# Routing tables for three, five, seven and eight eighths of the tokens, eight result buffers, and larger groups of sends

### What is the reference?

```python
x = x + conv_attention(group_norm(x))
t = to_tokens(x)
t = t + axial_attention(layer_norm(t))
flat = layer_norm(t).reshape(-1, 64)
probs = softmax(flat @ router_w.T)                 # 8 experts
topk_probs, topk_idx = top_k(probs, 2)
gates = topk_probs / (sum(topk_probs) + 1e-9)
h = silu(flat @ w1[e].T) * (flat @ w3[e].T)        # hidden size 682, for each chosen e
out = sum(gates[e] * (h @ w2[e].T))                # over the two chosen experts
t = t + out
```

### What was edited?

There are four tables, for 3, 5, 7 and 8 eighths, in place of three for 4, 6 and 8; they serve tiles 0 to 4, 5 to 12, 13 to 20, and 21 to 38 (before: 0 to 8, 9 to 16, and 17 to 38). The results, gates and numbers have 8 buffers each, for 4, and the loop is of eight tiles, for four. Four eighths are sent ahead of the first scatter, with one wait to four sends; the eighths 4 to 7 are sent in three pieces each, of six, six and four sends with one wait at the end, one piece ahead of each of the first 12 scatters.

```diff
+TABLES = (3, 5, 7, PAIRS)
...
-    return (4, 6, PAIRS)[table]
+    return TABLES[table]
+
+
+def sure_tiles(table):
+
+    return 2 * chunks_in_table(table) * PAIR * P // SLOT - EXPERTS + 1
 
 
 def table_of(k):
 
-    return 0 if k <= 2 * chunks_in_table(0) * PAIR * P // SLOT - EXPERTS else 1 if k <= 2 * chunks_in_table(1) * PAIR * P // SLOT - EXPERTS else 2
+    return next(t for t in range(len(TABLES)) if k < sure_tiles(t) or t == len(TABLES) - 1)
...
         x = [tmp(f"ex_x{i}", [P, R, C + ROW]) for i in range(4)]
-        ex_gate = [tmp(f"ex_gate{i}", [P, R]) for i in range(4)]
-        ex_id = [tmp(f"ex_id{i}", [P, R], I32) for i in range(4)]
+        OUTS = 8
+        ex_gate = [tmp(f"ex_gate{i}", [P, R]) for i in range(OUTS)]
+        ex_id = [tmp(f"ex_id{i}", [P, R], I32) for i in range(OUTS)]
...
-        out = [tmp(f"ex_out{i}", [P, R, C]) for i in range(4)]
+        out = [tmp(f"ex_out{i}", [P, R, C]) for i in range(OUTS)]
...
-        ROUNDS = (TOK * 2 // SLOT - 1 - EARLY) // 4
+        ROUNDS = (TOK * 2 // SLOT - 1 - EARLY) // OUTS
...
             for k in range(EARLY):
-                body(k, k % 4, k // 4)
+                body(k, k % OUTS, k // OUTS)
             if tables is not None:
-                eng.wait_ge(tables, 3)
-            with eng.Fori(EARLY // 4, EARLY // 4 + ROUNDS) as i:
-                for u in range(4):
-                    body(4 * i + u, u, i)
-            for k in range(EARLY + 4 * ROUNDS, FTILES):
-                body(k, k % 4, k // 4)
+                eng.wait_ge(tables, 4)
+            with eng.Fori(EARLY // OUTS, EARLY // OUTS + ROUNDS) as i:
+                for u in range(OUTS):
+                    body(OUTS * i + u, u, i)
+            for k in range(EARLY + OUTS * ROUNDS, FTILES):
+                body(k, k % OUTS, k // OUTS)
...
-                def send(m, first, last):
+                def send(m, first, last, at_once):
                     if first == 0:
                         eng.wait_ge(slots_n, m + 1)
                         eng.wait_ge(rows_n, m + 1)
...
                             tile = m * PAIR + t
                             eng.indirect_dma_start(s.slot_x[:, :], bass.IndirectOffsetOnAxis(slot[:, k, tile:tile + 1], 0),
                                                    rows[m % RING][:, k, t, :], None).then_inc(sent[m], 16)
-                        eng.wait_ge(sent[m], 16 * 2 * (t + 1))
+                        if (t + 1 - first) % at_once == 0 or t == last - 1:
+                            eng.wait_ge(sent[m], 16 * 2 * (t + 1))
 
                 def scatter(k):
                     eng.wait_ge(oc_n, k + 1)
                     for j in range(R):
-                        eng.indirect_dma_start(s.chosen_out[:, :], bass.IndirectOffsetOnAxis(ex_id[k % 4][:, j:j + 1].bitcast(U32), 0),
-                                               out[k % 4][:, j, :], None, bounds_check=2 * TOK - 1, oob_is_err=False).then_inc(added[k % 4], 16)
+                        eng.indirect_dma_start(s.chosen_out[:, :], bass.IndirectOffsetOnAxis(ex_id[k % OUTS][:, j:j + 1].bitcast(U32), 0),
+                                               out[k % OUTS][:, j, :], None, bounds_check=2 * TOK - 1, oob_is_err=False).then_inc(added[k % OUTS], 16)
 
                 eng.wait_ge(s.blank_n, 16)
-                for m in range(5):
-                    send(m, 0, PAIR)
+                send(0, 0, PAIR, 2)
+                send(1, 0, PAIR, 2)
+                send(2, 0, 4, 2)
+                send(2, 4, PAIR, 2)
+                send(3, 0, PAIR, 2)
                 for k in range(FTILES):
+                    m, piece = 4 + k // 3, k % 3
+                    if m < PAIRS:
+                        send(m, (0, 3, 6)[piece], (3, 6, PAIR)[piece], 3)
                     scatter(k)
-                    if k < 12:
-                        send(5 + k // 4, k % 4 * 2, k % 4 * 2 + 2)
-                for i in range(4):
-                    eng.wait_ge(added[i], adds(len(range(i, FTILES, 4))))
+                for i in range(OUTS):
+                    eng.wait_ge(added[i], adds(len(range(i, FTILES, OUTS))))
...
                 def weights(k, par):
-                    known = owner[0] if not sym(k) and k < FIRST else owner[2]
+                    if not sym(k) and k <= EARLY:
+                        eng.wait_ge(tab_n, table_of(k) + 1)
+                    known = owner[table_of(k) if not sym(k) and k <= EARLY else 3]
...
+                def count_rows(t):
+                    mine.then(eng.scalar_tensor_tensor(count[:, :], base[:, :], 0.0, first_slot[:, :], ALU.add, ALU.subtract))
+
                 def count_full(t):
                     now, last = t % 2, 1 - t % 2
-                    mine.then(eng.scalar_tensor_tensor(count[:, :], base[:, :], 0.0, first_slot[:, :], ALU.add, ALU.subtract))
...
                     for t in range(2):
                         if chunk(g, 4) is not None and chunk(g, 4) + 1 == chunks_in_table(t):
+                            count_rows(t)
                             count_full(t)
                             list_full(t)
                             keep_table(t)
...
-                def keep(k, buf, quarter):
-                    if sym(k) or k >= 4:
-                        eng.wait_ge(added[buf], adds(quarter))
+                def keep(k, ring, eights):
+                    buf, quarter = ring % 4, 2 * eights + ring // 4
+                    if sym(k) or k >= OUTS:
+                        eng.wait_ge(added[ring], adds(eights))
                     eng.wait_ge(x_in[buf], 32 * (quarter + 1))
-                    eng.tensor_copy(ex_gate[buf][:, :], x[buf][:, :, 2 * C])
-                    eng.tensor_copy(ex_id[buf][:, :], x[buf][:, :, 2 * C + 1]).then_inc(gate_n, 1)
-
-                def result(k, buf):
+                    eng.tensor_copy(ex_gate[ring][:, :], x[buf][:, :, 2 * C])
+                    eng.tensor_copy(ex_id[ring][:, :], x[buf][:, :, 2 * C + 1]).then_inc(gate_n, 1)
...
                 def routing_beside(k, c):
                     if (k, c) == (0, 1):
                         slots(PAST - 1)
+                        count_rows(2)
                     if (k, c) == (0, 4):
                         first_choice(PAST)
                     if (k, c) == (1, 1):
...
                         scaled(PAST)
                     if (k, c) == (4, 1):
                         count_full(2)
+                    if (k, c) == (4, 4):
+                        list_full(2)
                     if (k, c) == (5, 1):
-                        list_full(2)
+                        keep_table(2)
+                        count_rows(3)
                     if (k, c) == (5, 4):
                         shares(PAST)
                     if (k, c) == (6, 1):
+                        count_full(3)
+                    if (k, c) == (6, 4):
+                        list_full(3)
+                    if (k, c) == (7, 0):
                         rank_rests()
-                    if (k, c) == (6, 4):
+                    if (k, c) == (7, 2):
                         list_rests()
-                    if (k, c) == (7, 1):
-                        keep_table(2)
-
-                def body(k, buf, quarter):
-                    par = buf % 2
+                    if (k, c) == (7, 4):
+                        keep_table(3)
...
```

More of the change, by code:

```diff
@@ L1045, in dispatch_and_experts @@
         added_to, table_f = tmp("rt_added_to", [P, FTILES]), tmp("rt_table_f", [P, FTILES])
-        table = [tmp(f"rt_table{i}", [P, FTILES], I32) for i in range(3)]
-        owner_raw, owner = tmp("rt_owner_raw", [P, FTILES], I32), [tmp(f"rt_owner{i}", [P, FTILES], I32) for i in range(3)]
+        table = [tmp(f"rt_table{i}", [P, FTILES], I32) for i in range(4)]
+        owner_raw, owner = tmp("rt_owner_raw", [P, FTILES], I32), [tmp(f"rt_owner{i}", [P, FTILES], I32) for i in range(4)]
         x = [tmp(f"ex_x{i}", [P, R, C + ROW]) for i in range(4)]
-        ex_gate = [tmp(f"ex_gate{i}", [P, R]) for i in range(4)]
-        ex_id = [tmp(f"ex_id{i}", [P, R], I32) for i in range(4)]
+        OUTS = 8
+        ex_gate = [tmp(f"ex_gate{i}", [P, R]) for i in range(OUTS)]
+        ex_id = [tmp(f"ex_id{i}", [P, R], I32) for i in range(OUTS)]
         xt = [tmp(f"ex_xt{i}", [P, SLOT]) for i in range(2)]
@@ L1076, in dispatch_and_experts @@
             sem(f"ex_{n}") for n in ("gate", "x", "xt", "w13", "w2", "h1", "h3", "act", "h", "y", "y_copied", "o", "o_halves", "o_copied"))
-        added = [sem(f"ex_added{i}") for i in range(4)]
+        added = [sem(f"ex_added{i}") for i in range(OUTS)]
         slot_x = s.slot_x[:, :].rearrange("(k p r) c -> k p r c", p=P, r=R)
@@ L1084, in dispatch_and_experts @@
         Z = PAIR + 1
-        FIRST = 9
         def home_of_x(m):
@@ L1327, in turn_out, with body @@
                     last.then_inc(eo_n, 1)
-                def body(k, buf, quarter):
-                    par = buf % 2
+                def body(k, ring, eights):
```

(30 more changed lines are left out.)

### What did one profiled run look like?

One profiled execution on the slowest core, in us unless ns is written; L12 is line 12 of the kernel. 1 busy time (PEld: TensorE's weight loads), 2 busy tenths in 40 slices (PEclk: granted clock), 3 DMA queues, 4 the chain that ended last, 5 costly groups with the idle time before them and its releaser, 6 DMA issues. The chain is left out here.

```text
span 1043.8 us, 24131 instructions
## 1 busy us (share of the span) xinstructions
PE 850.2 (81%) x8576; PEld 518.8 (50%) x8576; DVE 599.4 (57%) x1359; ACT 476.8 (46%) x933; POOL 412.7 (40%) x524
## 2 busy tenths in 40 slices
PE   4683999999997899799984078999787999999910
PEld 4453678777776566487773033333222333333510
DVE  1360778877784566457886045675443655556613
ACT  1131566666664334444551044655443555555500
POOL 0000455555553101004445544565556644434650
PEclk9875999999998799999996579999987999999965
DMA  6226000000001990000000031121102211221108
GB/s 182 60 77 118 24 10 8 9 10 10 10 5 48 340 286 3 2 2 17 18 19 19 18 69 34 42 52 40 43 28 50 51 45 36 45 44 43 29 2 241
DMA packets 103175, 57.15 MB, mean 55 GB/s; under 512 B 68005, under 2 KB 97537, under 8 KB 103104
## 3 DMA queue, kind: packets, MB, share of 16 engines
q1 hardware_dynamic: 85568, 45.56, 17.0%
q0 software_dynamic: 9088, 8.55, 2.7%
q10 hardware_dynamic: 8448, 2.10, 0.9%
HBM read 26.02 MB, written 28.97 MB: 53 GB/s over the span
## 5 line engine op out<-in xcount | busy, mean ns | idle before, releaser
L1691 DVE TENSOR_TENSOR norm_T<-norm_T,bank 114x512 f32<-114x512 f32 (+7 forms) x234 | 143.2, 636 | 189.5 <-ACT norm_T L1420 186.3
L1307 PE MATMUL bank<-ex_xt,ex_w 64*114 64x512 f32 (+7 forms) x936 | 216.4, 585 | 24.8 <-DVE norm_T L1691 20.4
L1194 POOL DMA_INDIRECT chosen_out<-ex_out,ex_id x156 | 155.9, 1000 | 148.1 <-DVE ex_out L1651 85.2
L1187 POOL DMA_INDIRECT slot_x<-rows,slots x128 | 124.2, 971 | 144.8 <-DMA slot_x<-rows,slots 88.5
L1420 ACT ACTIVATE norm_T<-bank 114x512 f32<-114x512 f32 (+7 forms) x234 | 129.8, 558 | 92.2 <-PE bank L1307 91.4
L1307 PEld LDWEIGHTS bank<-ex_xt,ex_w 64*114 64x114 f32 x936 | 77.0, 178 | 115.1 <-issue 86.8
L462 POOL TENSOR_TENSOR probs<-shifted,win_rden 128x512 f32<-128x512 f32 x64 | 66.8, 1044 | 104.0 <-DVE win_rden L656 97.4
L1317 PE MATMUL bank<-norm_T,ex_w 114*64 114x512 f32 (+7 forms) x468 | 105.3, 587 | 0.3 <-ACT ex_w L1407 0.3
L1317 PEld LDWEIGHTS bank<-norm_T,ex_w 114*64 114x64 f32 x468 | 31.0, 142 | 71.4 <-issue 56.3
L642 DVE TENSOR_REDUCE win_max<-ps_s 128x8 f32<-128x512 f32 x64 | 43.9, 686 | 36.5 <-PE ps_s L502 36.5
L1293 PE MATMUL bank<-ident,ex_x 128*128 128x128 f32 (+7 forms) x156 | 25.3, 286 | 45.1 <-DMA ex_x<-slot_x 45.1
(11 more groups left out here) (261 smaller groups left out, 1496.7 us busy)
## 6 DMA issues: line engine op xcount, KB each, us to landing
slot_x<-blank SPq DMA_DIRECT2D x1, 17028.0 KB, 56.4
ex_x<-slot_x SPq DMA_DIRECT2D x39, 132.0 KB, 2.8
ex_x<-slot_x SPq DMA_DIRECT2D x39, 128.0 KB, 2.9
w_in<-in_L_ffn_w_dram SPq DMA_DIRECT2D x24, 168.0 KB
chosen_out<-ex_out,ex_id POOLq DMA_INDIRECT x156, 2.2
wlocal_in<-in_L_conv_w_local_dram SPq DMA_DIRECT2D x2, 1152.0 KB, 7.2
norm_T<-in_x_dram SPq DMA_DIRECT2D x4, 512.0 KB, 8.8
residual<-in_x_dram SPq DMA_DIRECT2D x4, 512.0 KB, 7.7
```

The costliest lines, as they stand in the source:

```text
L1187: eng.indirect_dma_start(s.slot_x[:, :], bass.IndirectOffsetOnAxis(slot[:, k, tile:tile + 1], 0), rows[m % RING][:, k, t, :], None).then_i ...
L1194: eng.indirect_dma_start(s.chosen_out[:, :], bass.IndirectOffsetOnAxis(ex_id[k % 4][:, j:j + 1].bitcast(U32), 0), out[k % 4][:, j, :], Non ...
L1307: eng.matmul(ps[b][0:HCHUNK, 0:width(k)], w13[par][halves(i), c * HCHUNK:(c + 1) * HCHUNK], xt[par][halves(i), 0:width(k)], start=True, st ...
L1691: eng.tensor_tensor(h[par][:, c, 0:width(k)], act[c % DEEP][:, 0:width(k)], ps_3[c % deep3(k)][0:HCHUNK, 0:width(k)], ALU.mult).then_inc(h ...
```

### How long did it take before?

| what | before |
|---|---|
| median of 3 runs | 1047.59 us (1045.04 to 1059.59) |
| profiled execution, its own time | 1045.54 us |
| its span | 1043.8 us |
| mean granted TensorE clock | 0.906 |
| busy PE / DVE / ACT / POOL | 850.2 / 599.4 / 476.8 / 412.7 us |
| sends (L1187), 128 instructions | 124.2 us busy, 971 ns each |
| scatters (L1194), 156 instructions | 155.9 us busy, 1000 ns each |

### What was predicted before the run?

GpSimd's sends were taken to delay the experts' start, and its pace, through four result buffers, to hold TensorE back. 36 + 22 - 11 = 47, with 2 us for the clock about 49 us won: 999 us, 984 to 1015.

### Faster or slower?

The kernel now needs 4.7% less time.

| | before | after |
|---|---|---|
| median | 1045.74 us (10 runs) | 996.83 us (10 runs) |
| profiled execution, its own time | 1045.54 us | 998.45 us |
| its span | 1043.8 us | 996.3 us |
| mean granted TensorE clock | 0.906 | 0.918 |
| first result, from the span's start | 633.1 us | 598.5 us |

The ratio after to before is 0.9534, 95% interval 0.9511 to 0.9557: 4.7% faster. A "result" is the start of VectorE's scaling of a tile into `ex_out`, in the timeline.

The account below looks back on a forecast made before the run.

Parts of the forecast that it names:

- The wait at the first tile goes: Experts' start: TensorE's 39.1 us wait for its first tile vanishes, but for some 3 us; 36 us won.
- three eighths in 25 us each: GpSimd's sends before the first tile: the first table's three eighths take 75 us from 471 us, landing near 546 us.
- hidden first steps: At the first tile: VectorE's and ScalarE's first steps, which the wait hid, keep some 3 us of it.
- the 2 us that it added for the clock: TensorE's clock no longer falls in the gap before the experts; 2 us won.
- Eight buffers let TensorE run ahead: Stretches from 740 us: four result buffers hold TensorE back, 19 us lost; eight win 19 to 22 us.
- GpSimd's pace does not improve: GpSimd during the experts: 12.6 us a tile before; with a whole eighth to three tiles, 13.1 us a tile.
- 8 us of waits at tiles 5 and 13: First tiles of new tables come near the landing of eighths 4 and 6; 8 us allowed for such waits.
- 3 us for the fourth table: The fourth table's work on VectorE; 3 us allowed as a loss.
- the forecast 620: Tile 5's last piece waits behind scatters 0 and 1, near 620 us; TensorE would want it near 612.
- 9.2 us each of the forecast: TensorE undisturbed in the experts: 96 matmuls in 20 us, 44 to a tile, so 9.2 us a tile.

### Why was the prediction right, and the step of it that failed?

The main cause of the measured gain is that GpSimd waits once for four or six sends and no longer for every two. One wait to every four sends, put alone into the kernel before, took it from 1046.8 to 1005.9 us, a gain of 40.9 us where the whole change gains 48.9; the changed kernel with a wait to every two sends took 1024.9 us, a loss of 28.0 us. Undisturbed, a group of sends ends in a wait of about 1.5 us for their landing whether two or four are in flight, so an eighth of the tokens costs 4 waits and not 8. GpSimd's sending held the experts up at the first tile, which TensorE awaited for 39.1 us, and at tile 17, whose table wanted all eight eighths and which was loaded at 801 us, right after the last send. In between it delayed the scatters that free the result buffers: VectorE waited 16.0 us for them, and 3.8 us with the larger sends alone.

- **The wait at the first tile goes, 36 us won: right.** The first tile is turned in at 569.2 us for 603.7, the first result comes 34.6 us sooner. The forecast gave it to three eighths in 25 us each; they took 26 us each, and the last of the three had landed by 552 us for the forecast 546, still ahead of attention's end. Of the 39.1 us 4.6 were not won, since attention ended at 569.2 us for 564.6. The 3 us that the forecast took off for hidden first steps and the 2 us that it added for the clock were not seen: from the turn of the first tile to the first result both kernels took 29.3 us, and in both the granted clock was low at its start (0.52 from 600 to 610 us before, 0.63 from 570 to 580 us after). Larger sends alone cut the wait from 39.1 to 11.7 us; the first table of three eighths brings the rest. That table with small sends starts the experts early as well (first result at 601.5 us), but they then wait at tiles 5 and 13, and the whole kernel gained only 5.8 us that way.
- **Eight buffers let TensorE run ahead, 19 to 22 us won: the size was near, the cause wrong.** This is the step that failed. The stretch of tiles 10 to 17 lost 24.9 us before and nothing after. But eight buffers alone left the kernel at 1045.75 us, ratio 0.9993: TensorE ran on at full pace past 780 us and then waited 19.8 us for tile 17, where it had waited 6.0 us. Two limits stood behind one another, the buffers and the landing of the last eighth, and the prediction saw only the nearer. Without the eight buffers the changed kernel takes 1004.8 us, so they are worth 7.9 us once the sends are faster.
- **GpSimd's pace does not improve, 13.1 us a tile for 12.6: right, and the wrong quantity.** In the timelines it is 13.7 us, and 13.6 before (tiles 3 to 11). But the scatters start 34.6 us earlier, and each group of sends now stands ahead of its scatter and not behind it, so the last send begins at 751.7 us for 797.8. The tables count too: tile 17 now wants only seven eighths, which had landed by 713 us, and tile 21, the first that wants all eight, was loaded at 772.6 us and did not wait. That the eighths land earlier was the gain; the pace hid it.
- **8 us of waits at tiles 5 and 13 and 3 us for the fourth table: right in sum.** Tiles 1 to 9 lost 11.7 us more than before. The load of tile 5 was issued at 628.4 us for the forecast 620, but TensorE needed it only at 629.5 us, for the forecast 612, since its first tiles took longer than the 9.2 us each of the forecast; two misses nearly made up for each other. TensorE waited 2.4 us for it by the trace, and result 3, which hangs on that load, came 17.6 us behind result 2 for a pace of 9.5. Tile 13 did not wait. Of the 11.7 us, 6.2 lie in the gap before result 3. The granted clock was 0.83 from 630 to 640 us and 0.66 from 640 to 650. How the 11.7 us divide between the late load, the added counting and the lower clock was not measured apart.
- **The whole:** 999 us were forecast, within 984 to 1015, and 996.8 measured. It was right in its sum, because the sum took the stalls' sizes from the profile; it gave one of them to the wrong part, and would have forecast a gain of some 20 us for the buffers alone. That the sum held all the same was luck: the larger sends, which it credited only with the first tile, were made in the same change.

The Trainium skill, in "DMA: Bandwidth & Descriptors", section "Anatomy of one DMA — SWDGE (gpsimd) path", says that the fixed cost of about 2.0 us of a DMA from GpSimd is for the most part the wait for the write's receipt, and not its setup. The traces agree with the figure in that a send landed 2.2 us after its issue (the median, before and after; the longest took 4.3 and 3.8 us). What the wait is made of no run here shows.

### What carries over to other kernels?

When a producer is late in two ways, for buffers and for data, a change to one may move nothing: before crediting a stall to the buffers, look when the next thing that needs the producer's last piece is issued (here the load of tile 17). An engine that waits for its own DMAs after every two of them pays the landing time each time; a wait to four or six was a small edit. And a finer table that lets the first tile start earlier is worth only what is not waited for at the tables behind it: with small sends 31.5 us at the start became 5.8 us in the end.

### What did the runs show of the hardware?

- The shortest landing wait of grouped indirect sends does not grow from two to four in flight: most waits are 1.48 to 1.55 us with either. Where a scatter follows that waits for nothing else, the gap is at its shortest 2.0 us, behind two, four and six sends alike. Longer waits occur with either grouping: 13 of 51 between sends were over 1.65 us in the kernel before (up to 3.6 us, at 514 us), 6 of 16 in the changed kernel (up to 3.7 us, at 564 us, just after SyncE had loaded the first four tiles). The one at 514 us had no load of a tile near it, so the loads are not the only cause; what the others are is open.
- The granted TensorE clock fell some us after TensorE stopped, and rose some us after it went on. In the kernel with eight buffers alone TensorE stopped at 786.8 us; read in stretches of 4 us, the clock was 0.99 until 792 us and then 0.50, its lower level. TensorE took up work again at 806.7 us, and the clock stayed at 0.50 to 812 us; eight matmuls of 512 columns took 3.76 us there, and 1.98 us at the full clock.
- With the same attention work, the first tile was turned in at 569.2 us in the changed kernel and at 565.4 us in the one with four buffers, neither with a wait for its data; the stretch from 540 to 560 us had a granted clock of 0.74 and 0.91, with TensorE busy for 17.2 of 20 us in both. What lowered it is open.
